# A new order of tasks on the engines, and some tasks moved between VectorE, ScalarE and GpSimd, in a fused attention and two-layer local-attention kernel

### Which function is being tuned?

```python
x = x + layernorm(causal_attention(layernorm(x)))   # 16 heads of 8, 4 groups of keys and values, rope
x = x + layernorm(two_local_layers(layernorm(x)))   # the function below, twice

def _layer(x, ...):                                  # 8 heads of 64, windows of 64 tokens
    h = shift_token(x)
    q, k, v = split(h @ wqkv)
    q, k = l2norm(q) * qs, l2norm(k) * ksc
    q, k = rotary_xpos(q, k)
    o = local_attention(q, k, v)                     # a window looks at itself and at the one before
    x = x + o @ wo
    h = layernorm(shift_token(x)) * lg + lb
    a, g = split(h @ w1 + b1)
    return x + (a * gelu(g)) @ w2 + b2
```

### What does the change do?

Only the string `ORDER` differs. It holds the same 1,107 tasks in another order, and with other choices between the two forms of the tasks that have two. The list was found by a search whose model lets GpSimd and those VectorE operations that take two operands from SBUF exclude each other. Counted over the list:

| task | before: GpSimd or ScalarE / VectorE | after |
| --- | --- | --- |
| `rope_add` (GpSimd) | 26 / 6 | 25 / 7 |
| `scale` (GpSimd) | 25 / 7 | 21 / 11 |
| `weigh` (GpSimd) | 21 / 11 | 20 / 12 |
| `causal_copy_max` (ScalarE) | 7 / 1 | 6 / 2 |
| `causal_copy_o` (ScalarE) | 4 / 4 | 8 / 0 |
| `causal_copy_q` (ScalarE) | 8 / 0 | 7 / 1 |
| `copy_q` (ScalarE) | 13 / 3 | 10 / 6 |
| `copy_k` (ScalarE) | 15 / 1 | 12 / 4 |
| `copy_v` (ScalarE) | 14 / 2 | 15 / 1 |
| `copy_p` (ScalarE) | 15 / 17 | 21 / 11 |
| `copy_o` (ScalarE) | 9 / 7 | 7 / 9 |

The diff replaces nearly all lines of the list. Two places of it, around the Newton step of the first sequence in the first layer and that of the second sequence in the second layer:

```diff
-limit:0:0:0 rope:3:0:0 causal_select:37:0:1 rope_add_v:4:0:0 seed:0:0:0 causal_values:13:0:1 causal_values:15:0:1 newton:0:0:0
...
+limit:0:0:0 causal_select:33:0:1 rope_add_v:2:0:0 seed:0:0:0 rope_add:4:0:0 causal_values:10:0:1 causal_exp:32:0:1 newton:0:0:0
...
-shift_v:0:1:0 scores:0:1:0:pa row_max:1:1:0 exp:2:1:0 newton:0:1:1 scale_v:2:1:1 scale_v:3:1:1 row_max:0:1:0 rope_add:5:1:1
...
+copy_v:1:1:1 rope_add:7:1:1 limit:0:1:1 rope_add:6:1:1 scores:1:1:0:pb row_max:0:1:0 seed:0:1:1 newton:0:1:1 exp:0:1:0
+row_max:1:1:0 scale:4:1:1 copy_v:0:1:1 turn_q:2:1:1:s3 scale_v:7:1:1 exp:1:1:0 scale_v:0:1:1 turn_k:3:1:1:s1
```

More of the change, by code:

```diff
@@ L89 @@
[L89 to L127, removed]
@@ L183 @@
-rope:0:0:1 ffn_center:0:0:0:s2 project_v:0:0:1:s3 ffn_center:1:0:0:s1 exp:3:0:0 h:1:0:1 copy_v:0:0:1 ffn_copy:1:1:0 invert:1:0:0
-low:1:0:1 project_qk:1:0:1:pa project_v:1:0:1:s3 weigh:0:0:0 weigh:1:0:0 p_turn:1:0:0:s0 project_qk:2:0:1:pb square:1:0:1
-ffn_copy:0:0:0 square_sums:1:0:1 copy_p:1:0:0 ffn_copy:1:0:0 square:2:0:1 p_turn:0:0:0:s2 rope:1:0:1 project_v:3:0:1:s0
-project_v:2:0:1:s1 copy_v:1:0:1 copy_v:2:0:1 copy_p:0:0:0 rope_add:0:0:1 rope_add:1:0:1 project_qk:3:0:1:pa square_sums:2:0:1
@@ L187 @@
-weigh:2:0:0 weigh:3:0:0 p_turn:3:0:0:s3 square:3:0:1 rope:2:0:1 shift_v:0:0:0 values:0:0:0:s1 rope_add:3:0:1 rope_add:2:0:1
-square_sums:3:0:1 p_turn:2:0:0:s2 copy_o:0:0:0 scores:2:0:0:pb copy_p:3:0:0 copy_p:2:0:0 limit:0:0:1 values:1:0:0:s1 seed:0:0:1
-newton:0:0:1 copy_v:3:0:1 row_max:2:0:0 out:0:0:0:s3 rope:3:0:1 rope_add:4:0:1 scale_v:2:0:1 copy_o:1:0:0 rope_add:5:0:1 exp:4:0:0
-scale:5:0:1 exp:5:0:0 rope_add_v:7:0:1 scale:1:0:1 scale:4:0:1 turn_k:2:0:1:s2 out:1:0:0 turn_k:0:0:1:s0 turn_q:2:0:1:s1
@@ L208 @@
-gate:2:0:1:s1 down:0:0:1:s0 rope:1:1:0 project_qk:2:1:0:pb square:2:1:0 square_sums:2:1:0 gelu:2:0:1 hidden:2:0:1:s2 rope:2:1:0
-project_qk:3:1:0:pa down:1:0:1 project_v:0:1:0:s3 square:3:1:0 product:2:0:1 down:2:0:1 square_sums:3:1:0 project_v:2:1:0:s1
-limit:0:1:0 seed:0:1:0 result:0:0:1 project_v:3:1:0:s2 rope_add:3:1:0 copy_v:0:1:0 rope_add:4:1:0 newton:0:1:0 rope_add:2:1:0
-h:0:1:1 low:0:1:1 project_qk:0:1:1:pb result:1:0:1 rope_add:5:1:0 rope:3:1:0 scale:2:1:0 square:0:1:1 scale:0:1:0 scale:1:1:0
@@ new lines @@
+causal_rope_add:0:0:0 causal_pack:0:0:0 causal_add_bias:0:0:1 causal_k_turn:0:0:0:s2 causal_rope_add:1:0:0 causal_pack:1:0:0
+causal_project:1:0:1:s3 causal_copy_k:0:0:0 causal_q_turn:3:0:0:s0 causal_add_bias:1:0:1 causal_q_turn:1:0:0:s1
+causal_rope_sin:1:0:1 causal_rope_cos:0:0:1 causal_rope_cos:1:0:1 causal_q_turn:0:0:0:s3 causal_copy_q:1:0:0 causal_copy_q:0:0:0
+causal_scores:10:0:0:pa causal_rope_add:1:0:1 causal_copy_q:3:0:0 causal_q_turn:2:0:0:s2 causal_row_max:10:0:0
+causal_scores:9:0:0:pb causal_pack:1:0:1 causal_copy_q:2:0:0 causal_scores:2:0:0:pa causal_row_max:9:0:0 causal_q_turn:0:0:1:s1
@@ new lines @@
+causal_q_turn:2:0:1:s3 causal_copy_q:0:0:1 causal_row_max:2:0:0 split_high:0:0:0 causal_scores:7:0:0:pb causal_row_max:7:0:0
+causal_scores:8:0:0:pa causal_q_turn:1:0:1:s0 causal_row_max:8:0:0 causal_scores:6:0:0:pb causal_copy_q:1:0:1
+causal_q_turn:3:0:1:s2 causal_row_max:6:0:0 causal_scores:3:0:0:pa causal_scores:0:0:0:pb causal_row_max:3:0:0
+causal_scores:1:0:0:pa causal_row_max:0:0:0 ffn_shift:0:1:0:s1 causal_row_max:1:0:0 causal_scores:12:0:0:pb causal_copy_q_v:2:0:1
+causal_max_turn:0:0:0:s0 causal_rope_sin:0:0:1 causal_scores:21:0:0:pa ffn_gain:0:1:0 causal_copy_max:0:0:0 causal_copy_q:3:0:1
@@ new lines @@
+causal_row_max:12:0:0 causal_scores_t:9:0:0:s3 causal_scores_t:1:0:0:s0 causal_exp:9:0:0 causal_scores_t:3:0:0:s1
+causal_scores_t:4:0:0:s2 causal_row_max:21:0:0 causal_select:9:0:0 causal_scores_t:2:0:0:s3 causal_exp:4:0:0
+causal_scores:11:0:0:pb causal_exp:1:0:0 causal_scores_t:6:0:0:s2 causal_row_max:11:0:0 causal_scores:13:0:0:pa causal_exp:2:0:0
+causal_select:1:0:0 causal_exp:3:0:0 causal_scores_t:5:0:0:s0 causal_select:2:0:0 causal_row_max:13:0:0 causal_scores_t:8:0:0:s3
+causal_exp:6:0:0 causal_select:3:0:0 causal_scores:20:0:0:pb causal_exp:8:0:0 causal_select:4:0:0 causal_rope_add:0:0:1
@@ new lines @@
+causal_select:6:0:0 causal_scores:15:0:0:pa causal_row_max:20:0:0 causal_select:8:0:0 causal_scores_t:0:0:0:s1
+causal_scores_t:7:0:0:s2 causal_exp:0:0:0 causal_max_turn:1:0:0:s3 causal_row_max:15:0:0 causal_scores:17:0:0:pb
+causal_select:0:0:0 causal_copy_max:1:0:0 causal_pack:0:0:1 causal_values:0:0:0:s1 causal_exp:7:0:0 causal_row_max:17:0:0
+causal_exp:5:0:0 causal_scores:5:0:0:pa causal_select:5:0:0 causal_k_turn:0:0:1:s3 causal_select:7:0:0 causal_row_max:5:0:0
+causal_scores:14:0:0:pb causal_copy_k:0:0:1 causal_scores_t:12:0:0:s2 causal_row_max:14:0:0 causal_values:1:0:0 tables:0:1:0
@@ new lines @@
+causal_select:13:0:0 causal_scores_t:19:0:0:s3 causal_exp:18:0:0 causal_scores_t:10:0:0:s1 causal_select:16:0:0
+causal_scores:18:0:0:pb causal_exp:19:0:0 causal_select:14:0:0 causal_scores:3:0:1:pa causal_exp:10:0:0 causal_row_max:18:0:0
+causal_select:18:0:0 causal_select:17:0:0 causal_max_turn:2:0:0:s2 causal_row_max:3:0:1 causal_select:10:0:0
+causal_scores_t:15:0:0:s0 causal_scores:19:0:0:pb causal_exp:15:0:0 causal_values:4:0:0:s3 causal_row_max:19:0:0
+causal_select:15:0:0 causal_select:19:0:0 causal_scores:8:0:1:pa causal_copy_max_v:2:0:0 causal_max_turn:3:0:0:s1
@@ new lines @@
+causal_row_max:8:0:1 causal_scores_t:20:0:0:s0 causal_scores_t:23:0:0:s2 causal_exp:20:0:0 causal_values:5:0:0 causal_exp:23:0:0
+causal_scores_t:21:0:0:s0 causal_copy_max:3:0:0 causal_scores_t:22:0:0:s2 causal_values:6:0:0 causal_exp:22:0:0
+causal_scores:9:0:1:pb causal_exp:21:0:0 causal_select:22:0:0 causal_values:7:0:0 causal_select:23:0:0 causal_row_max:9:0:1
+causal_scores_t:26:0:0:s1 causal_select:21:0:0 causal_copy_o:1:0:0 causal_scores_t:29:0:0:s2 causal_scores:1:0:1:pa
+causal_exp:29:0:0 causal_exp:26:0:0 causal_select:29:0:0 causal_scores_t:27:0:0:s0 causal_select:26:0:0 causal_scores_t:25:0:0:s3
@@ new lines @@
+causal_row_max:1:0:1 causal_exp:27:0:0 causal_scores:14:0:1:pb causal_select:20:0:0 causal_exp:25:0:0 causal_o_turn:0:0:0:s2
+causal_select:27:0:0 causal_scores_t:24:0:0:s1 causal_select:25:0:0 causal_divide:0:0:0 causal_scores_t:28:0:0:s0
+causal_scores:20:0:1:pa causal_copy_v:0:0:1 causal_row_max:14:0:1 causal_exp:28:0:0 causal_values:8:0:0:s3 causal_exp:24:0:0
+causal_select:28:0:0 tables:0:0:0 causal_select:24:0:0 causal_scores_t:33:0:0:s2 causal_values:10:0:0 causal_exp:33:0:0
+causal_scores:15:0:1:pb causal_values:9:0:0 causal_scores_t:32:0:0:s0 causal_row_max:20:0:1 causal_o_turn:1:0:0:s1
@@ new lines @@
+causal_exp:32:0:0 causal_values:11:0:0 causal_row_max:15:0:1 causal_scores_t:30:0:0:s2 causal_copy_o:2:0:0 causal_scores:7:0:1:pa
+causal_exp:30:0:0 causal_scores:6:0:1:pb causal_row_max:7:0:1 causal_select:30:0:0 causal_scores_t:35:0:0:s0
+causal_scores_t:31:0:0:s3 causal_exp:35:0:0 causal_row_max:6:0:1 causal_scores_t:34:0:0:s2 causal_scores:2:0:1:pa
+causal_exp:31:0:0 causal_select:35:0:0 causal_exp:34:0:0 causal_select:32:0:0 causal_scores_t:36:0:0:s0 causal_row_max:2:0:1
+causal_scores_t:39:0:0:s3 causal_exp:36:0:0 causal_scores_t:38:0:0:s2 causal_exp:39:0:0 causal_scores:0:0:1:pb causal_divide:1:0:0
@@ new lines @@
+causal_exp:38:0:0 causal_select:39:0:0 causal_select:38:0:0 causal_scores_t:37:0:0:s0 causal_row_max:0:0:1 causal_select:34:0:0
+causal_o_turn:2:0:0:s3 causal_exp:37:0:0 causal_scores:16:0:1:pa causal_select:33:0:0 causal_select:31:0:0 causal_divide:2:0:0
+causal_max_turn:0:0:1:s1 causal_select:36:0:0 causal_row_max:16:0:1 causal_values:12:0:0:s2 causal_select:37:0:0
+causal_copy_max:0:0:1 causal_scores_t:6:0:1:s0 split_low:0:0:0 causal_scores:19:0:1:pb causal_values:14:0:0
+causal_scores_t:5:0:1:s3 causal_values:13:0:0 causal_row_max:19:0:1 causal_exp:5:0:1 causal_scores:13:0:1:pa causal_values:15:0:0
@@ new lines @@
+causal_row_max:13:0:1 causal_scores_t:4:0:1:s1 causal_copy_o:3:0:0 causal_scores:18:0:1:pb causal_exp:6:0:1 causal_o_turn:3:0:0:s3
+causal_exp:4:0:1 causal_row_max:18:0:1 causal_scores_t:8:0:1:s2 causal_select:6:0:1 causal_scores_t:9:0:1:s0 causal_exp:8:0:1
+causal_select:5:0:1 causal_scores:5:0:1:pa causal_divide:3:0:0 causal_scores_t:7:0:1:s1 causal_row_max:5:0:1
+causal_attn_turn:0:0:0:s2 causal_exp:7:0:1 causal_scores:11:0:1:pb causal_copy_attn:0:0:0 causal_select:7:0:1
+causal_scores_t:0:0:1:s3 causal_row_max:11:0:1 causal_scores:10:0:1:pa causal_exp:0:0:1 causal_out_project:0:0:0:s1
@@ new lines @@
+causal_exp:9:0:1 causal_row_max:10:0:1 causal_select:0:0:1 causal_select:9:0:1 causal_scores_t:2:0:1:s2 causal_out_bias:0:0:0
+causal_scores_t:1:0:1:s3 causal_select:8:0:1 causal_exp:2:0:1 causal_scores_t:3:0:1:s0 causal_exp:1:0:1 causal_variance:1:0:0
+causal_max_turn:1:0:1:s1 causal_select:2:0:1 causal_scores:4:0:1:pb causal_exp:3:0:1 causal_select:1:0:1 causal_select:3:0:1
+ffn_center:0:1:0:s2 causal_seed:1:0:0 causal_select:4:0:1 causal_values:0:0:1:s3 causal_copy_max:1:0:1 causal_rstd:1:0:0
@@ new lines @@
```

(56 more changed lines are left out.)

153 lines of the change are left out of this document (47 added, 106 removed).

### Where does the old version spend its time?

One profiled execution on the slowest core, in us unless ns is written; L12 is line 12 of the kernel. 1 busy time (PEld: TensorE's weight loads), 2 busy tenths in 40 slices (PEclk: granted clock), 3 DMA queues, 4 the chain that ended last, 5 costly groups with the idle time before them and its releaser, 6 DMA issues.

```text
span 318.1 us, 6700 instructions; the slowest of 8 cores (316.3 to 318.1 us)
## 1 busy us (share of the span) xinstructions
PE 277.5 (87%) x2438; PEld 185.7 (58%) x2438; DVE 268.1 (84%) x566; ACT 194.0 (61%) x531; POOL 139.0 (44%) x261
## 2 busy tenths in 40 slices
...
DMA packets 4832, 9.88 MB, mean 31 GB/s; under 512 B 704, under 2 KB 3520, under 8 KB 4544
## 3 DMA queue, kind: packets, MB, share of 16 engines
...
## 4 chain that ended last, share of the span: by engine, by line
PE 41%; DVE 38%; issue 8%; ACT 6%; POOL 1%; DVEq 0%; ACTq 0%; POOLq 0%
DVE causal_own L924 6%; PE psum L1217 4%; PE psum L1367 4%; DVE local_own L1006 4%; PE psum L1345 4%; PE psum L1376 4%; PE psum L1355 4%; PE psum L1252 3%; DVE ss L988 3%; PE psum L1239 3%; PE psum L1169 3%; PE psum L1394 3%; DVE crossed_qk L1008 2%; PE psum L1342 2%; DVE crossed_qk L1007 2%
## 5 line engine op out<-in xcount | busy, mean ns | idle before, releaser
L728 ACT ACTIVATE causal_own<-psum 128x512 f32<-128x512 f32 x80 | 43.7, 609 | 24.2 <-PE psum L1239 24.0
L924 DVE TENSOR_REDUCE causal_own<-psum 128x2 f32<-128x768 f32 (+3 forms) x44 | 48.3, 1123 | 7.2 <-PE psum L1220 7.0
L534 POOL TENSOR_TENSOR local_own<-local_own,crossed_qk 128x512 f32<-128x512 f32 x26 | 33.8, 1318 | 37.4 <-DVE crossed_qk L1008 37.4
L795 ACT ACTIVATE local_own<-psum,neg_max 128x128 f32<-128x128 f32 x128 | 45.3, 388 | 4.0 <-DVE neg_max L1020 3.5
L616 POOL TENSOR_TENSOR idle<-idle 128x1 f32<-128x1 f32 x80 | 18.0, 225 | 56.8 <-ACT causal_own L728 56.7
L550 POOL TENSOR_TENSOR local_own<-local_own,rden 128x512 f32<-128x512 f32 x21 | 24.2, 1165 | 35.6 <-DVE rden L1073 35.6
L1217 PE MATMUL psum<-causal_kT,causal_qT 128*128 128x512 f32 (+3 forms) x128 | 30.4, 346 | 2.6 <-DVE causal_own L924 1.5
L1239 PE MATMUL psum<-causal_qmT,causal_kT 128*128 128x384 f32 (+3 forms) x128 | 30.7, 346 | 0.6 <-ACT causal_own L728 0.6
L545 POOL TENSOR_TENSOR local_own<-local_own,rs 128x512 f32<-128x512 f32 x25 | 29.3, 1194 | 3.7 <-DVE rs L349 3.0
L640 POOL TENSOR_SCALAR_AFFINE_SELECT causal_own<-causal_own 128x256 f32<-128x256 f32 (+1 forms) x80 | 29.5, 369 | 0.0
L795 ACT ACTIVATION_READ_ACCUMULATOR local_own<-psum,neg_max 128x1 f32 x128 | 29.1, 227 | 0.0
...
## 6 DMA issues: line engine op xcount, KB each, us to landing
...
```

The costliest lines, as they stand in the source:

```text
L534: eng.tensor_tensor(qk[b][:, i, which], qk[b][:, i, which], crossed_of(i, l, b)[:, which], ALU.add).then_inc(roped[on_vector("rope_add", n ...
L728: act.activation(probs_c[b][:, f % SLOTS], bank, ACT.Exp, scale=SCALE1).then_inc(read, 1)
L795: last = act.activation(probs[b][:, h % 4, i, :], bank[:, a, i * P:(i + 1) * P], ACT.Exp, bias=neg_max[b][:, h, i:i + 1], accum_out=sums[b ...
L924: dve.tensor_reduce(qpack[b][:, i, js[0]:js[-1] + 1, two, NEG_MAX].rearrange("p j g -> p g j"), bank[:, :, 0:len(js) * w].rearrange("p g ( ...
```

### How fast was the old version?

| | before |
| --- | --- |
| time, median of 3 runs | 320.45 us (319.88 to 320.63) |
| profiled execution | 319.85 us, span 318.1 us on its slowest core |
| TensorE busy | 277.5 us (87%) |
| VectorE busy | 268.1 us (84%) |
| ScalarE busy | 194.0 us (61%) |
| GpSimd busy | 139.0 us (44%) |
| chain that ended last | TensorE 41%, VectorE 38%, issue 8%, ScalarE 6%, GpSimd 1% |

### What happened to the run time?

New time over old: 1.014, so slower.

| | before | after |
| --- | --- | --- |
| time, median of 4 runs each | 320.16 us (319.02 to 320.63) | 324.30 us (322.64 to 325.82) |
| ratio | | 1.014, 95% interval 1.011 to 1.017 |
| profiled execution, span of its slowest core | 318.1 us | 320.9 us |

The account below looks back on a forecast made before the run. The prediction took VectorE and GpSimd, taking turns at SBUF and both full in the second layer, as the limit. Savings of 2.4 + 1.4 = 3.8 us, less 0.6 for new waits, left 3.2: 317.2 us, range 312.0 to 322.5.

Parts of the forecast that it names:

- The two engines take turns at SBUF: L545 scaling and weighing on VectorE: slowed by GpSimd's operations, excess 5.0 us over 7 scalings and 1.9 us over 11 weighings.
- Some 2.4 us saved in the first local stage: Chain of waits, first local stage: without overlap, a Newton step saves 0.6 us and two scalings 1.8 us.
- 1.4 us saved by moving four scalings in the second layer: Second layer, last sequence: four scalings moved from VectorE to GpSimd save 4 x (1.04 - 0.69) us if the engines exclude each other.
- About 0.6 us for the waits that a new order opens: Whole kernel: allowance for other waits opened by the new order, taken off the 3.8 us best-case gain, leaving 3.2 us.
- The strongest way to the other side: VectorE gains six operations (4.2 us), delays rope and maxima and starves TensorE: about 323 us; chance of slower overall 0.25.

### Why was the prediction wrong?

The forecast was 317.2 us, faster by 1%, in a range of 312.0 to 322.5 us. Measured: 324.3 us against 320.2, slower by 1.4% (1.1 to 1.7%).

**Main cause.** The new order of the tasks loses in the second layer. From the point where the first sequence's sums of squares are done in that layer, the kernel takes 96.0 us to the end in the median of the eight cores, where it took 92.2. With the old list (order and engines) from that point on, behind the new one, it takes 93.1 us (92.1 on the three cores whose clock did not fall in it) and the whole kernel 320.04 us, a ratio of 0.999 (0.997 to 1.002) to before. The loss is in two parts: the middle, up to the point where the second sequence has its sums, and the last part, from there to the end. With the old list only in the middle, the kernel took 322.38 us (1.006), with the old list only in the last part 322.10 us (1.005). With the new order and the old engines throughout the second layer it stayed at 324.57 us (1.016). That kernel and the one with the old list behind the new have the same list ahead of this point and the same engines behind it; but for one copy and some banks they differ in the order alone, 97.5 against 93.1 us there. What the new engines would do in the old order was not run.

**The two engines take turns at SBUF: right.** VectorE's weighing (L550) went from a mean of 866 to 688 ns and its scaling (L545) from a median of 1,411 to 951 ns; VectorE's busy time fell from 268.1 to 265.1 us though it got six more scalings, additions and weighings. The Trainium skill, in "SBUF — State Buffer", section "SBUF: two separate sides", says that a VectorE operation with two SBUF inputs and a GpSimd operation that reads SBUF lock each other out for a whole instruction. The traces agree: VectorE's scaling took 692 ns at the shortest and up to 1,751 ns beside GpSimd operations of 1,042 ns, so close to the sum of the two. The new list does not end the turns, though: over 692 ns each, the 7 scalings before lost 4.5 us together, and the 11 after lost 4.1.

**"Some 2.4 us saved in the first local stage": too large.** The prediction took this from a Newton step and two scalings that stood slowed in the chain of waits. From the first bias to the second sequence's sums in the first layer the kernel went from 146.7 to 145.4 us on core 0, 1.3 us less, and only 0.3 us less on two of the eight cores, the slowest among them; 1.1 us was lost again before the first sequence ended that layer (50.4 to 51.5). A task's excess on the chain is not what an order without it gains: the chain takes another way, and after the change GpSimd has 10% of it where it had 1%.

**"1.4 us saved by moving four scalings in the second layer": near in size for all engine choices together, by luck.** With the old engines in the new order, the second layer took 1.5 us longer (97.5 against 96.0 us from the first sequence's sums to the end). That is 33 tasks and not the four scalings, which weren't measured by themselves, and it is the sum of two opposite effects: the new engines cost 0.8 us in the middle, where the change gave VectorE two more tasks (with these two back on GpSimd it took 22.0 us instead of 22.8), and saved 2.3 us in the last part (73.2 against 75.5).

**"About 0.6 us for the waits that a new order opens": the step that failed.** In the second layer this term was 5.5 us on core 0 with the old engines (97.5 against 92.0 us), and 4.0 us were left with what the new engines give back, against a gain ahead of that layer of at most 0.8 us. I had looked at how the engines slow each other and left the order as a remainder, though the order is what the diff changes most.

Which waits make it up is not shown. Two stand out in the rows, and the runs speak against both as the cause by themselves. In the middle, TensorE had done two projections of v early and the other two were put behind, so it stood idle for 3.7 to 4.35 us on the low part of h, where it had waited 1.7 us; its clock fell to the lower level, and the next matmuls took 0.63 us instead of 0.39. But when extra work filled that gap, with the two tasks back on GpSimd, two cores kept the full clock through the whole middle and still took 21.9 us for it, as without the filling (22.0), and the kernel took 323.14 us. In the last part, three scalings in a row on VectorE took 4.08 us beside GpSimd's weighing and scaling instead of 3 x 0.69, and TensorE waited 1.59 us for a copy that stands behind them:

```profile
252.42 4.08 DVE L545 TENSOR_TENSOR local_own<-local_own,rs 128x512 f32<-128x512 f32 x3
...
257.26 0.63 PE L1320 MATMUL psum<-ident,local_own 128*128 128x128 f32 x4 [1.59 <-DVE local_own L1035]
```

But with the old engines in the new order, which takes two of these three scalings back to GpSimd, this wait was gone and the last part was longer still, 75.5 us. With the old engines the order costs 1.5 us in the middle (22.0 against 20.5) and some 4 us in the last part (75.5 against 71.5).

**The strongest way to the other side (VectorE fuller, TensorE starved, 323 us): near in time and half right.** TensorE was starved in the second layer, and VectorE's two added tasks cost 0.8 us of the middle; but giving VectorE its old share of work throughout that layer did not mend it, and the old order did.

**What stays open.** The median core loses 3.9 us in the second layer and had gained 0.8 us ahead of it on six cores and nothing on two, which makes 3.1 to 3.9 us; the medians of the kernels differ by 4.1 us (3.5 to 5.4 by the interval). The spans of the slowest cores in the two traced executions differ by only 2.8 us (318.1 and 320.9). The traced execution after was the fastest of its four, and the first addition of a bias began there at 9.2 to 10.9 us, in other executions with the same beginning of the list as late as 13.7 us; that such late starts make up the rest isn't shown. And which entries of the list make each part slower was not tried one by one.
